# Reordering the key loads of a paged-attention kernel: page numbers ahead of the wait, mask row last with a semaphore of its own

### What does this kernel compute?

```python
q = rope(rmsnorm(x @ Wq.T)); k = rope(rmsnorm(x @ Wk.T)); v = x @ Wv.T     # 32 query heads, 8 key heads, D = 128
kc = k_cache[block_table].reshape(bsz, 16 * 32, 8, 128)                    # 16 pages of 32 keys for each sequence
vc = v_cache[block_table].reshape(bsz, 16 * 32, 8, 128)
k_all, v_all = concatenate([kc, k], axis=1), concatenate([vc, v], axis=1)  # 544 keys
scores = einsum('bqhd,bkhd->bhqk', q, repeat(k_all, 4)) * SCALE
scores = where(valid, scores, -1e30)                                       # cached keys behind the sequence's length
o = einsum('bhqk,bkhd->bqhd', softmax(scores), repeat(v_all, 4))
x = x + (o.reshape(bsz, 32, 4096) @ Wo.T) @ w_ternary
...  # mixture of low-rank layers and a quantised gated layer on x
```

### What was edited?

SyncE reads the page numbers before it waits for the buffer. After the wait it issues the queries, the 16 pages, the new keys, and last the mask row. The mask row counts on a semaphore of its own, `mask_loaded`, for which VectorE waits before it masks the first unit of a sequence; ScalarE and TensorE wait for 17 transfers on `k_loaded` in place of 18.

```diff
+        mask_loaded = [sem(f"a_mask_loaded{i}") for i in range(2)]
...
-        K_LOADS = NPP + 2
+        K_LOADS = NPP + 1
...
                 par = unit // HK % 2
                 b = seq_of(tile, unit)
+                sp.reg_load(regs, keep["pages"][0:1, bass.ds(b * NPP, NPP)])
 
                 wait(sp, masked, unit_count(tile, unit) - HK)
...
                 sp.dma_start(q_seq[par].rearrange("p h f -> p (h f)"),
                              dram["q"].rearrange("n b p f -> p (n b) f")[:, b_at, :].rearrange("p n f -> p (n f)")).then_inc(q_loaded[par], 16)
-                sp.dma_start(k_seq[par][:, NPP].rearrange("p h t -> p (h t)"),
-                             dram["k"].rearrange("n b p f -> p (n b) f")[:, b_at, :].rearrange("p n f -> p (n f)")).then_inc(k_loaded[par], 16)
-                sp.dma_start(mask[par][:, :], dram["mask"][b_at, :].broadcast_to([P, KEYS])).then_inc(k_loaded[par], 16)
-                sp.reg_load(regs, keep["pages"][0:1, bass.ds(b * NPP, NPP)])
                 for j in range(NPP):
                     page = sp.snap(regs[j], min_val=0, max_val=PAGES - 1)
                     sp.dma_start(k_seq[par][:, j].rearrange("p h t -> p (h t)"),
                                  io["k_turned"][bass.ds(page, 1), :, :].rearrange("a p f -> (a p) f")).then_inc(k_loaded[par], 16)
+                sp.dma_start(k_seq[par][:, NPP].rearrange("p h t -> p (h t)"),
+                             dram["k"].rearrange("n b p f -> p (n b) f")[:, b_at, :].rearrange("p n f -> p (n f)")).then_inc(k_loaded[par], 16)
+                sp.dma_start(mask[par][:, :], dram["mask"][b_at, :].broadcast_to([P, KEYS])).then_inc(mask_loaded[par], 16)
...
                 if unit % HK == 0:
-                    wait(dve, k_loaded[par], loads_into(tile, unit) * 16 * K_LOADS)
+                    wait(dve, mask_loaded[par], loads_into(tile, unit) * 16)
```

### What does the profiler show before the change?

One profiled execution on the slowest core, in us unless ns is written; L12 is line 12 of the kernel. 1 busy time (PEld: TensorE's weight loads), 2 busy tenths in 40 slices (PEclk: granted clock), 3 DMA queues, 4 the chain that ended last, 5 costly groups with the idle time before them and its releaser, 6 DMA issues. The chain is left out here.

```text
span 2043.5 us, 51608 instructions
## 1 busy us (share of the span) xinstructions
PE 1992.2 (97%) x15184; PEld 1819.2 (89%) x15184; DVE 1616.9 (79%) x5063; ACT 1608.3 (79%) x3902; POOL 653.1 (32%) x827
## 2 busy tenths in 40 slices
PE   8999999999997999999999999999999999998998
PEld 6888888888886899999999999999999999998997
DVE  2678787777767978878978878977978878875997
ACT  4378888888877888888888888887988888885554
POOL 0067766666762122222222222221221221220000
PEclk9999999999998999999999999999999999999999
DMA  6644434433367888888887888888888888881111
GB/s 189 188 138 124 124 114 130 124 110 102 104 186 230 265 276 271 287 273 261 290 272 261 284 268 272 288 269 265 277 269 278 275 263 286 277 265 51 43 53 47
DMA packets 344561, 426.61 MB, mean 209 GB/s; under 512 B 31953, under 2 KB 279633, under 8 KB 344466
## 3 DMA queue, kind: packets, MB, share of 16 engines
q1 hardware_dynamic: 307072, 292.95, 46.6%
q0 software_dynamic: 36288, 132.14, 18.7%
q10 hardware_dynamic: 1106, 0.38, 0.1%
HBM read 370.68 MB, written 54.67 MB: 208 GB/s over the span
## 5 line engine op out<-in xcount | busy, mean ns | idle before, releaser
L1191 PE MATMUL outs<-probs_t,v_seq 128*128 128x128 f32 x4096 | 542.4, 276 | 0.0
L983 DVE CUSTOM_DVE_ANT_0 scored<-scores,mask_rows 128x544 f32<-128x544 f32 x512 | 368.6, 720 | 181.7 <-issue 159.2
L1191 PEld LDWEIGHTS outs<-probs_t,v_seq 128*128 128x128 f32 x4096 | 499.0, 192 | 0.1
L1057 ACT ACTIVATE probs<-scored,top 128x544 f32<-128x544 f32 x512 | 385.1, 752 | 2.7 <-DVE top L983 2.7
L1068 ACT ACTIVATE k_hi<-k_seq 128x544 fp32r<-128x544 f32 x416 | 273.5, 658 | 69.8 <-PE scores L1158 54.2
L1086 ACT ACTIVATE probs_t<-cached_t 128x512 f32<-128x512 f32 x512 | 299.8, 586 | 28.1 <-PE cached_t L1172 26.8
L1172 PE MATMUL cached_t<-ident,probs 128*128 128x128 f32 x2048 | 309.2, 274 | 10.7 <-ACT probs_t L1086 10.6
L1002 DVE TENSOR_TENSOR k_lo<-k_seq,k_hi 128x544 fp32r<-128x544 f32 x416 | 294.9, 709 | 14.7 <-ACT k_hi L1068 14.6
L945 POOL DMA_INDIRECT v_seq<-in_v_cache,rows_now x252 | 269.9, 1071 | 90.6 <-issue 90.5
L1158 PE MATMUL scores<-k_lo,q_hi 128*128 128x288 f32 x832 | 276.9, 333 | 11.6 <-DVE top L983 5.3
L943 POOL COPY rows_now<-value_rows 128x4 uint32 (+1 forms) x63 | 15.9, 252 | 838.2 <-PE outs L1191 445.1
(11 more groups left out here) (181 smaller groups left out, 3551.8 us busy)
## 6 DMA issues: line engine op xcount, KB each, us to landing
k_seq<-in_k_turned SPq DMA_DIRECT2D x1024, 128.0 KB, 2.7
q_kept<-x_in SPq DMA_DIRECT2D x128, 256.0 KB, 2.3
q_seq<-q_kept SPq DMA_DIRECT2D x64, 512.0 KB, 4.5
mask_rows<-mask_rows_kept SPq DMA_DIRECT2D x64, 272.0 KB, 3.4
v_seq<-in_w_turned SPq DMA_DIRECT2D x48, 256.0 KB, 3.7
v_kept<-x_in SPq DMA_DIRECT2D x128, 64.0 KB, 2.2
v_seq<-in_wo_turned SPq DMA_DIRECT2D x16, 512.0 KB, 3.9
k_kept<-x_in SPq DMA_DIRECT2D x32, 256.0 KB, 2.3
```

Source lines behind the costliest of these rows:

```text
L983: nc.vector.tensor_tensor_reduce(scored[:, unit % 2, :], scores[:, FIRST:LAST], mask[par][:, :], -SCALE, 3.0e38, ALU.add, ALU.min, top[:, ...
L1057: nc.scalar.activation(probs[:, s, :], scored[:, unit % 2, :], ACT.Exp, bias=top[:, s:s + 1], scale=-1.0, accum_out=total[:, s:s + 1]).the ...
L1191: ins = nc.tensor.matmul(outs[:, i, quad * P:(quad + 1) * P], v_seq[par][:, c, h * D:(h + 1) * D], probs_t[:, unit % 2, c, :], start=(c == ...
```

### How long did it take before?

| | |
|---|---|
| time, median of 3 runs | 2051.45 us (2049.25 to 2052.45) |
| the profiled execution's own time | 2045.35 us |
| its span in the trace | 2043.5 us |
| TensorE busy (matmul) | 1992.2 us, 97% |
| VectorE busy | 1616.9 us, 79% |
| ScalarE busy | 1608.3 us, 79% |
| GpSimd busy | 653.1 us, 32% |
| 1024 key page transfers of 128 KB, median from issue to landing | 2.7 us |
| 64 mask row transfers of 272 KB, median from issue to landing | 3.4 us |

### What did the forecast say?

The prediction took TensorE to bound the attention and expected some 9 of the 10 us that it stood idle behind late keys to come off the time before. It forecast 2042.5 us, range 2036 to 2050.

### Faster or slower?

Change in run time: -0.94%.

The changed kernel took 2031.67 us (median of 4 runs, 2031.04 to 2031.90) against 2051.95 us for the kernel before in the same comparison (2049.25 to 2053.94): ratio 0.9906, 95% interval 0.9890 to 0.9922. That is 20.3 us, more than double the forecast gain of 9 us and outside the predicted range. The profiled execution went from 2045.35 to 2031.04 us, 14.3 us.

A forecast was written before the change was run, and what follows sets the result against it.

The forecast's parts named there:

- the forecast gain of 9 us: On TensorE in the attention: some 9 of the 10 us idle behind late keys come back.
- the predicted range: Whole kernel: 2036 to 2050 us around 2042.5 us, with chance 0.7 of faster by over 0.2%.
- where it acts: ScalarE's high part, first reader of a sequence's keys: its 9 page waits, 14.9 us, reach TensorE through exponentials and probability copy.
- a late mask row is free: Mask row issued last: needed only three units after the first key, about 6 us later, so it should cost nothing.
- the ceiling of about 10 us: TensorE idle behind key waits: 10 times, 10.6 us, nine taken as ScalarE's waits; the most the change could gain.
- the profiled execution stood for the median: Whole kernel: waits read in the profiled execution of 2045.35 us, their cost subtracted from the median of 2051.45 us.
- 1.7 us off each wait: SyncE issues the key set complete about 1.7 us earlier; against a mean wait of 1.66 us, this removes most waits.
- The rival forecast: Pages bunched against value fetches delay mask row or values; TensorE waits 0.3 us per sequence, about 2070 us; slower: chance 0.05.

### Why the prediction missed on size

**Main cause.** The keys of one sequence in ten of fifteen tiles landed late because their last pages were issued just behind the start of GpSimd's fetch of the values. ScalarE could go on only 4.4 to 6.1 us after the last issue; in the five tiles with less overlap the keys were there within 3.1 to 3.4 us. The change puts the pages ahead of that fetch. With the key loads left as they were and only the value fetches started one unit later, the kernel took 2030.67 us against 2050.54 us before: the full gain of the change (2031.67 against 2051.95). With both, it took 2030.73 us. How the fetch slows the pages was not traced.

**Right: where it acts.** The prediction said that ScalarE's waits for key pages are what the change can remove, that they reach TensorE, and that a late mask row is free. All page waits are gone from the trace after, VectorE waits for nothing new, and every tile but the shorter last one takes 75.7 us.

**Wrong: the ceiling of about 10 us.** This is the step that failed. The prediction took TensorE's listed idle time behind the key waits, 10.6 us, as all that they could cost. In the same trace the stretch with these waits was 16.8 us longer than in the trace after (1200.86 against 1184.09 us): TensorE's listed idle time fell by 11.8 us, and with the same 10953 matmuls its busy time fell by 5.0 us. Matmul ends are modelled in these traces, which may be why part of a wait stands as busy time; that was not tried. A tile with a 1.74 us key wait took 77.32 us in place of 75.70, so a wait lengthens the attention nearly one for one. The longest cost more than itself: behind 2.10 us of idle TensorE the granted clock fell to 0.50, and the tile lost 3.8 us to a wait of 2.72. The prediction counted nine key waits; a tenth, of 1.9 us, stood under TensorE's scores in the view.

**Wrong: the profiled execution stood for the median.** The prediction read the waits in an execution of 2045.35 us and subtracted what they cost from a median of 2051.45. The kernel before ranged from 2045.03 to 2055.91 us over 19 runs, the changed kernel from 2031.04 to 2031.90 over 4. Another trace of what was in effect the old kernel (the page numbers written to be read twice, but read once when it ran; 2055.53 us) was 10.2 us longer than the profiled one, 6.9 us of it in the stretch with the key waits. So the waits cost between 16.8 us and 23.7 us in the two traces, and the 20.3 us between the medians lies within that. That all of the gain hangs on the collision is shown by the run with later value fetches. What makes the waits longer in one execution than in another is open.

**Wrong: 1.7 us off each wait.** The prediction let each wait shrink by the time gained in issuing the keys. It is more a matter of order than of amount: moving only the reading of the page numbers ahead of the wait, 1.1 us, already took the kernel to 2030.81 us and removed waits of up to 2.7 us, and in the tile looked at the last page then went out at 850.24, ahead of the first fetch at 850.41. Reordering the loads alone, with the page numbers read behind the wait, took it to 2037.73 us: the new keys, now last, were issued at 850.32, just where the fetch began (850.46), and ScalarE still waited 10.0 us for them. The prediction saw that the transfers ran under contention but did not ask with whom.

**The rival forecast** was that bunched pages and value fetches would delay each other and cost time. The fetch does delay the pages, but in the old kernel; the change separates the two.

**The mask row's traffic** is not the main cause. With its transfer cut from 272 KB to one row in the old place, the kernel took 2047.47 us against 2051.22 (ratio 0.9986, 0.9971 to 1.0001), and ScalarE still waited 17.3 us for pages.

The Trainium skill, "DMA: Bandwidth & Descriptors", section "Queues, rings and completion order", says that each transfer engine takes turns between the queues that have work, a packet at a time. The direction agrees: pages issued behind the start of a value fetch land at least 1.0 us later (4.4 to 6.1 us against within 3.1 to 3.4 us). By which turns the packets go was not traced here.

### What carries over to other kernels?

Where one queue's loads land late, look at what another queue starts in the same microsecond, and compare places that waited with places that did not: the order of the two issues may decide it, and delaying the transfer that has slack can be worth as much as hurrying the one that has none. Price a wait by the lengthening of the period it sits in (here 75.7 to 77.3 us a tile), not by the bottleneck engine's listed idle time. Look in the trace whether an instruction added to a kernel was executed at all before reading anything from its time. Where runs of a kernel spread, see first whether the profiled one is typical.

### What did the runs show of the hardware?

- Reading 16 page numbers into registers on SyncE took 0.97 us and delayed the next transfer issue by about 1.0 us: the first page followed the mask row by 1.64 us with the reading between them, against 0.64 us (841.41 to 842.05) with the reading moved ahead of the wait.
- In the tile with the 2.72 us key wait TensorE stood idle for 2.10 us; then its granted clock fell to 0.50 (1.2 GHz), and for some 3 us a matmul of 0.29 us took 0.44 us. The tile lost 1.1 us more than the wait. In every other tile between the first and the last mark the clock was 1.00. In the second trace of the old kernel a wait of 3.26 us did the same: clock down to 0.50, and 4.4 us lost.
- In every third tile GpSimd paused 0.9 us in place of 0.2 us before its first indirect fetch, with the same instructions. In the profiled execution of the old kernel none of the five tiles with that pause had a key wait; in its second trace two of them had short ones (0.26 and 0.34 us). What makes the pause was not tried.
